# Short-head attention scores in four row tiles and four PSUM banks

### Which function is being tuned?

```python
# layer 0, over (8, 128, 256)
scores = jnp.einsum('bkgld,bksd->bkgls', q, k) * scale
scores = scores + encoder_attention_mask[:, :, None, :, :]
attn = jax.nn.softmax(scores, axis=-1)
out = jnp.einsum('bkgls,bksd->bkgld', attn, v)
out = out.transpose(0, 3, 1, 2, 4).reshape(b, l, H)
out = out @ Wo + bo
...
# layer 3, self and cross attention
def attention(q, k, v, mask):
    scores = jnp.einsum('bhqd,bhkd->bhqk', q, k) / jnp.sqrt(jnp.float32(HD))
    scores = scores * mask - 10000.0 * (1.0 - mask)
    probs = jax.nn.softmax(scores, axis=-1)
    return jnp.einsum('bhqk,bhkd->bhqd', probs, v)
```

### Which lines change?

The queries are no longer masked and copied: the score product of a group reads 32 rows, those of its own heads, and four groups use the four bands of 32 rows and write to four different PSUM banks. Keys are still copied with a mask, but only as many copies as there are heads in 32 rows (4 in layer 0, 2 in layer 3). Four groups make a round. The scores of round r+1 wait until VectorE has masked all four groups of round r. PSUM now has four banks for scores, two shared by turned probabilities, turned heads and the output product, and two for the value products. The scale is moved to the eviction of the queries. The shift term of layer 3 is added by GpSimd. The masked scores have 8 buffers (6 in layer 3) in place of 4, and the turned probabilities 4 in place of 2. All loops are written out.

```diff
+        SB, TB, OB = env.bank[0:4], env.bank[4:6], env.bank[6:8]
...
-                    wait(pe, masked_done, g - 1)
-                    pe.matmul(SB[s % 2][:, :], qs[:, par, c, i, :], keys[:, par, c, :, :], start=True, stop=True)\
-                        .then_inc(scores_up, 1)
...
+            def scores(r):
+                b, c0 = divmod(r, RPS)
+                pe.wait_ge(staged, KC * (b + 1))
+                wait(pe, masked_done, 4 * r)
+                chunks = [c0] if RPS > 1 else range(KC)
+                n = SHARE * S
+                for i, c in enumerate(chunks):
+                    for j in range(TILES):
+                        rows = slice(ROWS * j, ROWS * (j + 1))
+                        mm = pe.matmul(SB[j][:, i * n:(i + 1) * n], q_all[rows, c, b * S:(b + 1) * S],
+                                       keys[rows, b % 2, c, :, :], start=True, stop=True)
+                        if i == len(chunks) - 1:
+                            mm.then_inc(scores_up[j], 1)
...
+            scores(0)
+            for s in range(LAST_STEP + 1):
+                if s % 4 == 0 and s // 4 + 1 < ROUNDS:
+                    scores(s // 4 + 1)
...
+                if s < GROUPS:
+                    turn(s)
...
+                elif first_pv < s <= GROUPS:
+                    values(s - 1)
...
+            def add_shift(g):
+                b = g // NG if per_sequence else 0
+                pool.wait_ge(masked_done, g + 1)
+                pool.tensor_tensor(masked[:, g % NM, :, :], masked[:, g % NM, :, :],
+                                   shift[:, b, :].unsqueeze(1).to_broadcast([P, 4, S]), ALU.add)\
+                    .then_inc(shifted, 1)
...
+            for r in range(ROUNDS):
+                if multiply:
+                    for j in range(TILES):
+                        add_shift(4 * r + j)
+                    if r == 1:
+                        before.pool_bias(pool)
+                if r % RPS == RPS - 1 and r // RPS + 2 < B:
+                    stage(r // RPS + 2)
...
+            for r in range(ROUNDS + 3):
+                if r < ROUNDS:
+                    g = 4 * r
+                    apply_mask(g)
+                    apply_mask(g + 1)
+                    maximum(g)
+                    apply_mask(g + 2)
+                    maximum(g + 1)
+                    apply_mask(g + 3)
+                    maximum(g + 2)
+                    maximum(g + 3)
+                for b in range(B):
+                    if last_round(b) + 3 == r:
+                        add_out(b)
+                    if last_round(b) + 1 == r:
+                        normalise(b)
```

More of the change, by code:

```diff
@@ L39, with __init__ @@
 class Product:
-    def __init__(self, lhs, rhs, n, out, bias, weights, half, normed):
+    def __init__(self, lhs, rhs, n, out, bias, weights, half, normed, scale=1.0):
         self.lhs, self.rhs, self.n, self.out, self.bias = lhs, rhs, n, out, bias
-        self.weights, self.half, self.normed = weights, half, normed
+        self.weights, self.half, self.normed, self.scale = weights, half, normed, scale
 def make_env(nc, ctx):
@@ L120 @@
 KV_HEADS, GROUP, HD0 = 8, 4, 8
+HD3 = 16
 def place_rows():
@@ L344, in _ @@
             dve.tensor_scalar(inv[:, 0:1], env.col("L1_xattn_bn_var"), 1e-5, None, ALU.add).then_inc(bn, 1)
+            dve.tensor_scalar(env.bq_scaled["a0"][:, :], env.col("L0_xattn_bq"), float(HD0) ** -0.5, None, ALU.mult)
             for n in range(KC * NHALF):
@@ L535, in __init__, with feature_products @@
         self.done = None
-def feature_products(env, w, normed, out, bias):
+def feature_products(env, w, normed, out, bias, scale=1.0):
     jobs = []
@@ L548, in feature_products @@
                 rhs=[(a_hi[:, c, cols], a_lo[:, c, cols]) for c in range(KC)],
-                n=HALF, out=out[:, f, cols], bias=bias[:, f:f + 1], weights=w, half=half, normed=normed))
+                n=HALF, out=out[:, f, cols], bias=bias[:, f:f + 1], weights=w, half=half, normed=normed,
+                scale=scale))
     return jobs
@@ L688, in run @@
                 else:
-                    ins = act.activation(job.out, src, ACT.Identity, bias=job.bias)
+                    ins = act.activation(job.out, src, ACT.Identity, bias=job.bias, scale=job.scale)
                 ins.then_inc(self.down, 1)
@@ L739, in dve_copy, with short_head_attention @@
         dve.wait_ge(self.down, 1)
-def short_head_attention(env, name, heads, hd, kv_heads, scale, mask, per_sequence, multiply,
+        for name, vector in (("sa", self.env.col("L3_xattn_b_qkv", 0, 2)), ("ca", self.env.col("L3_xattn_b_q"))):
+            dve.tensor_scalar(self.env.bq_scaled[name][:, :], vector, float(HD3) ** -0.5, None, ALU.mult)
+def short_head_attention(env, name, heads, hd, kv_heads, mask, per_sequence, multiply,
                          head_mask, q_all, k_all, v_all, w_o, v_bias, before, late=None,
@@ L756, in short_head_attention @@
     nc = env.nc
+    TILES, ROWS = 4, 32
     NG = heads // 4
-    CG = NG // KC
-    BODY = 2 * NG
+    RPS = NG // TILES
+    ROUNDS = B * RPS
+    GROUPS = B * NG
+    SHARE = ROWS // hd
     W = hd + 1
-    LT, LP = 3, 4
-    LN, LO, LH, LW, LA = LP + NG, LP + NG, LP + NG + 1, LP + NG + 2, LP + NG + 3
+    NM = 6 if multiply else 8
     with ExitStack() as stack:
         sb = env.scoped(stack)
-        masked = sb(name + "_masked", [P, 4, 4, S])
+        masked = sb(name + "_masked", [P, NM, 4, S])
         probs = sb(name + "_probs", [P, 4, 4, S])
[L770 to L775, removed]
+        group_mask = sb(name + "_group_mask", [P, SHARE])
+        keys = sb(name + "_keys", [P, 2, KC, SHARE, S])
         shift = None if not multiply else sb(name + "_shift", [P, mask.shape[1], S])
-        nmax = sb(name + "_nmax", [P, 4, 4])
-        probsT = sb(name + "_probsT", [P, 2, 4 * S])
+        nmax = sb(name + "_nmax", [P, NM, 4])
+        probsT = sb(name + "_probsT", [P, 4, 4 * S])
         rinv = sb(name + "_rinv", [P, 2, heads])
@@ L781, in short_head_attention @@
         heads_outT = sb(name + "_heads_outT", [P, 2, KC * S])
-        SB, TB, OB, TOB, WB = env.bank[0:2], env.bank[2:4], env.bank[4:6], env.bank[6], env.bank[7]
+        SB, TB, OB = env.bank[0:4], env.bank[4:6], env.bank[6:8]
         mask_made = env.sem(name + "_mask_made")
         staged = env.sem(name + "_staged")
-        gate = env.sem(name + "_gate")
-        scores_up = env.sem(name + "_scores_up")
+        scores_up = [env.sem(f"{name}_scores_up{j}") for j in range(TILES)]
         masked_done = env.sem(name + "_masked")
@@ L803, in short_head_attention, with heads_of, last_round, bank_free @@
             ahead = Norm(env, sb, name + "_ahead", ahead[0], ahead[1], 1e-5, SB, like=before.norm, halves=(0,))
-        block = stack.enter_context(nc.Block())
[L806 to L818, removed]
+        first_pv = before.STEPS if before.deferred else 1
+        def heads_of(g):
+            t = g % NG
+            if SHARE == 4:
+                return range(4 * t, 4 * t + 4)
+            return [2 * t, 2 * t + 1, heads // 2 + 2 * t, heads // 2 + 2 * t + 1]
+        def last_round(b):
+            return (b + 1) * RPS - 1
+        turn_step = {4 * (last_round(b) + 1) + 3: b for b in range(B)}
+        out_step = {4 * (last_round(b) + 2) + 3: b for b in range(B)}
+        LAST_STEP = 4 * (ROUNDS + 1) + 3
+        uses = []
+        for s in range(LAST_STEP + 1):
+            if s < GROUPS:
+                uses.append(("probs", s, turned_out))
+            if s in turn_step:
+                uses.append(("heads", turn_step[s], heads_turned_out))
+            if s in out_step:
+                uses.append(("out", out_step[s], added))
+        bank_of = {use[:2]: TB[i % 2] for i, use in enumerate(uses)}
+        user_before = {use[:2]: uses[i - 2] for i, use in enumerate(uses) if i >= 2}
+        def bank_free(pe, use, n):
+            if (use, n) in user_before:
+                _, k, sem = user_before[use, n]
+                pe.wait_ge(sem, k + 1)
+        block = stack.enter_context(nc.Block())
         if late:
@@ L826, in _, with stage @@
         def _(pool):
[L827 to L831, removed]
+            def stage(b):
+                for j in range(TILES):
+                    wait(pool, scores_up[j], (b - 1) * RPS)
                 for c in range(KC):
[L833 to L836, removed]
+                    pool.tensor_tensor(keys[:, b % 2, c, :, :],
+                                       k_all[:, c, b * S:(b + 1) * S].unsqueeze(1).to_broadcast([P, SHARE, S]),
+                                       group_mask[:, :].unsqueeze(2).to_broadcast([P, SHARE, S]), ALU.mult)\
                         .then_inc(staged, 1)
+            def add_shift(g):
[4 more added lines that the diff above has]
+                    .then_inc(shifted, 1)
             if not parts_ready:
@@ L842, in _ @@
             pool.wait_ge(before.down, before.ready_half)
-            stage(0, 0)
-            stage(1, 1)
-            before.pool_bias(pool)
```

(215 more changed lines are left out.)

4 lines of the change are left out of this document (1 added, 3 removed).

### What did one profiled run look like?

How to read it: one execution, slowest core, us unless ns; L and a number is a source line. 1 busy time by engine, 2 the same in 40 slices (tenths; PEclk the granted TensorE clock), 3 DMA queues, 4 the chain that set the end, 5 groups by cost and what they waited for, 6 DMA issues and landing times. The chain is left out here.

```text
span 1165.6 us, 21705 instructions
## 1 busy us (share of the span) xinstructions
PE 1083.5 (93%) x6789; PEld 920.9 (79%) x6789; DVE 735.3 (63%) x1806; ACT 596.9 (51%) x1742; POOL 312.2 (27%) x375
## 2 busy tenths in 40 slices
PE   6999999889999999979999999987987998799989
PEld 5777777769999999858999999975965777577768
DVE  3366666755666666674555666587636994679683
ACT  2588786445445554424555555533235773467541
POOL 1421250531122222222211222006143311523070
PEclk9899999889999999989999999997988996779789
DMA  3600000210011111001010100004000000000001
GB/s 102 166 24 1 0 0 1 82 37 10 28 37 36 36 36 36 21 18 37 11 38 28 36 9 0 0 1 165 1 1 1 1 0 1 1 1 0 1 1 37
DMA packets 30562, 30.24 MB, mean 26 GB/s; under 512 B 2955, under 2 KB 29478, under 8 KB 30502
## 3 DMA queue, kind: packets, MB, share of 16 engines
q1 hardware_dynamic: 29158, 28.34, 7.9%
q10 hardware_dynamic: 1344, 1.15, 0.3%
HBM read 28.43 MB, written 1.05 MB: 25 GB/s over the span
## 5 line engine op out<-in xcount | busy, mean ns | idle before, releaser
L1444 ACT ACTIVATE la_probs<-bank,la_nmax 128x129 f32<-128x129 f32 x256 | 92.1, 365 | 227.0 <-DVE la_nmax L1524 227.0
L1532 DVE COPY la_probsT<-bank 128x256 f32<-128x256 f32 x128 | 53.8, 420 | 155.7 <-PE bank L1337 155.7
L1227 POOL CAST la_wo_hi<-la_wo_raw 128x512 fp32r<-128x512 f32 x16 | 10.3, 646 | 347.6 <-PE bank L89 347.4
L939 ACT ACTIVATE a_probs<-a_masked,a_nmax 128x128 f32<-128x128 f32 x256 | 81.8, 390 | 25.4 <-DVE a_nmax L1012 25.3
L87 PE MATMUL bank<-la_wo_hi,la_o_lo 128*128 128x256 f32 x256 | 83.1, 325 | 1.2 <-DVE x L1555 1.2
L1350 PE MATMUL bank<-la_probsT,la_v 128*128 128x128 f32 x512 | 80.5, 280 | 3.3 <-DVE la_o_lo L1548 2.7
L1540 DVE TENSOR_SCALAR la_probs_n<-la_probs,la_rinv 128x129 f32<-128x129 f32 x256 | 79.9, 355 | 4.5
L1323 PE MATMUL bank<-la_kT,la_qT 128*128 128x130 f32 x512 | 78.9, 276 | 1.9 <-ACT la_qT L1428 1.0
L87 PE MATMUL bank<-la_w_hi,ctx_lo 128*128 128x256 f32 x256 | 72.8, 284 | 1.7 <-ACT la_v L1435 1.7
L1350 PEld LDWEIGHTS bank<-la_probsT,la_v 128*128 128x128 f32 x512 | 68.0, 193 | 7.3 <-issue 7.0
L1323 PEld LDWEIGHTS bank<-la_kT,la_qT 128*128 128x128 f32 x512 | 67.8, 190 | 6.2 <-issue 5.9
(11 more groups left out here) (327 smaller groups left out, 3200.9 us busy)
## 6 DMA issues: line engine op xcount, KB each, us to landing
la_w_raw<-in_L_xattn_wq SPq DMA_DIRECT2D x16, 256.0 KB, 2.7
la_w_raw<-in_L_xattn_wk SPq DMA_DIRECT2D x16, 256.0 KB, 3.2
la_w_raw<-in_L_xattn_wv SPq DMA_DIRECT2D x16, 256.0 KB, 3.5
la_wo_raw<-in_L_xattn_wo SPq DMA_DIRECT2D x16, 256.0 KB, 2.9
L_xattn_w_fc<-in_L_xattn_w_fc SPq DMA_DIRECT2D x2, 1024.0 KB, 11.3
L_xattn_w<-in_L_xattn_w SPq DMA_DIRECT2D x2, 1024.0 KB, 9.9
ctx_tok<-in_ctx ACTq DMA_DIRECT2D x1, 1024.0 KB, 7.9
x<-in_x SPq DMA_DIRECT2D x1, 1024.0 KB, 6.6
```

The costliest lines, as they stand in the source:

```text
L939: ins = act.activation(probs[:, s % 4, h, :], masked[:, s % 4, h, :], ACT.Exp, bias=nmax[:, s % 4, h:h + 1])
L1444: ins = act.activation(probs[:, b % 2, h, 0:S + 1], SB[b % 2][:, h * T:h * T + S + 1], ACT.Exp, bias=nmax[:, b % 2, h:h + 1], accum_out=de ...
L1532: dve.tensor_copy(probsT[:, (b - LT) % 2, :], TB[:, 0:2 * S]).then_inc(turned_out, 1)
```

### How long did it take before?

| what | before |
|---|---|
| time, median of 3 runs | 1151.87 us (1147.47 to 1152.81) |
| span of the profiled execution | 1165.6 us |
| TensorE matmul busy | 1083.5 us, 93% |
| VectorE, ScalarE, GpSimd busy | 735.3, 596.9, 312.2 us |
| mean granted TensorE clock | 0.940 |
| layer 0, row maximum (L1012) of one group | 686 ns |
| layer 3, self: shift add (L1008) of one group on VectorE | 857 ns |
| layer 3, cross: shift add (L1008) of one group on VectorE | 892 ns |
| layer 0, 60 to 180 us: TensorE busy, granted clock | all of it, 1.00 |

### What did the forecast say?

TensorE was taken to pace the first attention, VectorE with TensorE close behind layer 3's. Savings of 17 us there and 10 to 17 in each of layer 3's two made about 45 off: 1106 us, range 1080 to 1142.

### What happened to the run time?

Change in run time: +4.3%.

The changed kernel takes 1202.70 us (median of four runs) beside 1152.34 us of the kernel before: the ratio is 1.0432, with a 95% interval of 1.0385 to 1.0478. It is slower by over 4 per cent. The ratio leaves out the longest of the four executions of each kernel, 1221.11 and 1167.56 us, which ran in a slower state, and that of the kernel before is the one in its profile. So the profiled executions differ by 34.4 us only (1200.0 less 1165.6), not by the 50 between the medians. The trace of before holds the 20 us at a clock of 0.50 that the prediction cites the earlier trace rows; whether the shorter executions hold them too, no trace shows.

The account below looks back on a forecast made before the run.

Parts of the forecast that it names:

- TensorE paces layer 0, and the scores would cost a quarter: Layer 0's attention: TensorE sets the pace at 2.26 us a group; scores fall from 1.08 to about 0.27 us a group.
- TensorE to about 1.4 us: First attention: TensorE falls to about 1.4 us a group, ScalarE then paces at about 1.95; 125 us, 17 less.
- The other side: A third of the stages at the lower clock, TensorE partly idle between rounds: near 1185 us; chance of slower 0.11.
- Layer 3, 10 to 17 us less in each attention: Layer 3's two attentions: shift moves to GpSimd, groups take 2.2 to 2.4 us, 70 to 77 against 86.7 and 90.8.

### Why was the prediction wrong?

The forecast was 1106 us (1080 to 1142), from 1152; the time is 1203.

**The main cause.** The changed kernel's TensorE ran layer 0's attention at about half its clock: 0.56 on average from 60 to 180 us, where the kernel before had 1.00. What that costs shows inside the changed kernel: a round of four groups took 12.46 and 13.84 us at a clock of 0.50 and 7.72 us at 1.00. Layer 0 took 36 us more, which is all of the difference between the two profiled executions; the medians differ by 50, and the rest is placed by no trace. Fewer rows in the score products are enough to lower the clock, without the waits of the new order. The kernel before, with nothing changed but its score products reading 32 (in layer 3, 64) rows in place of 128, fell to a clock of 0.50 and took 1453 us, with layer 3 at 0.50 too. The changed kernel, with a useless product on all 128 rows added to each group, had 1.00 from 80 to 200 us and took no longer than without it (1202 us). With the same product on 32 rows it had 0.50 and took 1501 us. With a useless product of half the columns on 128 rows it had 1.00 from 60 to 180 us and took 1169 us, 33 us less than the changed kernel without it.

**TensorE paces layer 0, and the scores would cost a quarter.** Right. The four products of a round took 1.14 us at the full clock, 0.28 a group, against 0.27 forecast. The Trainium skill says, in "TensorEngine Tiling (Array Packing)", section Key Properties, that different tiles can load weights and multiply in parallel; the trace agrees, with the 1.14 us of four groups beside the 1.08 that one took before.

**"TensorE to about 1.4 us", so ScalarE sets the pace at 1.95.** This is the step that failed. It took TensorE's prices at the clock of before and let them stand after its work had changed. For the full clock the pace was right, as far as one round shows: the round that lay at 1.00 from start to end took 7.72 us, 1.93 a group, with ScalarE busy all the time. Through most of layer 0 the clock was down and TensorE set the pace: turns came every 2.45 us and rounds took 12.46 and 13.84, 3.1 and 3.5 us a group. Over the whole of layer 0 the mask steps came 2.77 us apart (174.2 us over 63), where 1.95 was forecast and the kernel before took 2.26.

**The other side.** The prediction did name the lower clock as the strongest way to be slower, with 1185 us, and gave slower a chance of 0.11. It had the wrong reason: TensorE idle between rounds. In the changed kernel TensorE was busy 20.00 of 20.00 us at 0.50, as it was at 1.00 in the kernel before. Nor does 1185 come out of its own numbers: a third of the 128 groups at 5 us in place of about 2.1 adds some 120 us to 1106 and ends near 1230. The Trainium skill, in "TensorE: Matmul & The Clock Gate", section What's actually happening, names two states, 1.2 and 2.4 GHz; the rows agree, with 0.50 and 1.00.

**Layer 3, 10 to 17 us less in each attention.** Wrong: from one feed-forward layer to the next it took 311.3 us after 312.1, and the profiled execution of before is itself longer than its median (1165.6 us beside 1152.34). The mask steps came 2.64 us apart (81.8 us over 31), where 2.2 to 2.4 was forecast. The shift add on GpSimd takes 1.27 us a group, where 1.04 or more was forecast from a key copy of the same shape, and the clock was 0.61 to 0.84 from 920 to 1000 us. How the missing gain divides between the two was not isolated.

**The order has a share in the clock.** With the score products alone put back to 128 rows, in the new order, the clock was 0.75 to 0.91 from 60 to 180 us and the time 1238 us, so putting them back does not undo the loss. There the four full products of a round come together and take 3.6 to 6.3 us, and the clock was seen to rise during them and to fall before the round was over. Spread one to a group, as in the kernel before or as the useless product, they went with a clock of 1.00.

### What carries over to other kernels?

A matrix product made smaller at the clock of the old profile is not yet a shorter stage: read the granted clock of the stage first, and ask what the other work of TensorE does there without the product that is to shrink. Here zero rows that looked like waste were part of what ran at the full clock. A useless full-width product, put in one group at a time, is a cheap probe: if the granted clock of the stage rises and the time falls although TensorE does more, the clock was the cause. A time that merely stays is no proof, for another engine may have set the pace.

### What was not expected of the hardware?

TensorE stayed at the lower level for stretches of over 100 us while it had work all the time: with the added products on 32 rows, every window of 20 us from 60 to 220 us shows 20.00 us busy and a clock of 0.50. Sixty-four of 128 rows fared no better than 32: in the kernel before on its own rows, layer 3's self attention was at 0.50 from 1063 to 1180 us. A product on 32 rows is no shorter by itself, 587 ns at the least against 592 on 128 rows, so all of the gain of row tiles has to come from running them side by side.
